# Edge words of a two-layer graph attention kernel made for four source tiles at a time in place of two

## The chip, the cores and the metric

The program runs on the 8 cores of one Trainium2 chip. Each core works on 2 of the 16 graphs, with no traffic between cores. The time is the device time of the slowest core in microseconds. An engine of a core takes its own instructions in order and waits on semaphores for the others: TensorE (PE), VectorE (DVE), ScalarE (ACT), GpSimd (POOL) and SyncE (SP).

## The reference, cut to what matters

Two layers of graph attention over 1024 nodes of 512 features with 8 heads of 64, each followed by a residual sum and a layer norm. For one layer:

```
h   = x @ W                                     # per head 64 columns
e   = leaky_relu(s1[i] + s2[j], 0.2)            # one score for each pair (i, j) and head
att = softmax(where(adj > 0, e, -inf), axis=j)
x   = layernorm(x + act(att @ h))               # act is relu in layer 0, nothing in layer 1
```

## The kernel before, in words

A *unit* is one layer of one graph: units 0 and 1 are layer 0 of graphs 0 and 1, units 2 and 3 layer 1 of them. A unit has 8 heads, so there are 32 heads (G = 0 to 31) in one stream. The exponential of a leaky ReLU of s1 + s2 is, on either side of zero, a product of a factor of i and a factor of j. So a head needs no exponential for each pair, but only the sign of s1 + s2 for each pair: the matrix `pos` marks the edges with a sum above zero and `neg` those below, both in fp8, and TensorE multiplies each with its own scaled copy of h (`y_parts`, in a high and a low fp16 part).

For a head, source nodes lie in 8 tiles of 128 (`T = 8`), each tile with 1024 target nodes.
- TensorE spreads the row of s over all partitions in PSUM (`rows_of_s`, `s_ps`).
- ScalarE writes the sign of each tile into `neg` (`sign_tile`, 8 instructions for a head), and the high parts of `y` into `y_parts` (`high_part`).
- VectorE turns signs into edges, CHUNK source tiles at a time, on int32 words of four fp8 values: `neg_edges` shifts the word of signs and ANDs it with the adjacency mask, `pos_edges` XORs the result with the mask. With CHUNK = 2 an instruction has 128 x 512 words, and a head has 4 pairs.
- GpSimd scales h (`scale_head`, `y`, two instructions), subtracts for a low part (`low_part_v`), and for the head before weights and adds the two sums (`combine`: `sums`, `o`).
- TensorE multiplies for each of 8 tiles of targets (`attend`, 8 + 8 matmuls into one of 4 accumulators), VectorE reads two accumulators with one instruction (`read_acc`, L781).

All is written out by hand as one stream for each engine, in 8 steps (`it`) for each head. In the steps of head G the signs, edges and `y_parts` of head G + 1 are made: ScalarE has tiles 0 and 1 at step 0, tile 2 at step 2, tiles 3 and 4 at step 3, and 5, 6, 7 at steps 4, 5, 6, with `high_part` at steps 1 and 2. VectorE has the edge pairs at steps 1, 3, 4 and 6 (`EDGES_AT`). Within a step its order is `weights` (step 0), `neg_edges`, `low_part_q` (step 4), a statistic of the layer norm, `read_acc` (steps 1, 3, 5, 7), `pos_edges`, `add_residual` (step 6), and other work. TensorE waits for the edges only at the first tile of targets of a head, ahead of the first source tile of each chunk:

```
if it == 0 and k == 0 and t % CHUNK == 0:
    pe.wait_ge(edges, NCHUNK * G + t // CHUNK + 1)
```

and for the read of an accumulator four tiles back. Between these TensorE and ScalarE prepare the next unit at fixed steps: transposes of x, projections of 256 columns and their scores (TURN, PROJECT, PROJECT_HIGH), in heads 1 to 5 and in pieces of 5, 6, 7, 0 and 1; and in heads 5 to 7 a guard for the exponents (`guard_a` to `guard_c`) that goes to and fro between VectorE and TensorE. In unit 0 VectorE also has the masks, the score weights and the row statistics of graph 1. FILL adds the mean for nodes without neighbours (L832) in heads 4, 5 and 7; NORM and APPLY are the layer norm of the unit before.

Of the kernel before, what the change touches and what calls it, by code (L numbers as in the profile page):

```python
# [50 lines left out]
TOP = 2.0 ** 15  # L51
SLACK = 1.03
LEAST = 2.0 ** -100
CHUNK = 2
NCHUNK = T // CHUNK
PAIR = 2
PAIRS = T // PAIR
# [12 lines left out]
def gat_two_layers(nc, x, adj, W0, att0, b0, W1, a1, a2, ident_in, select_in, out):  # L70
    ctx = ExitStack()
    with ctx:
# [180 lines left out]
        def graph(u):  # L253
            return u % B
# [4 lines left out]
        def signs_by_act(G, tiles):  # L259

            return T * G + min(tiles, T - V_SIGNS) if G == 0 else T * G + tiles - V_SIGNS
# [369 lines left out]
        def _(dve):  # L631
# [113 lines left out]
            def edge_words(G, c):  # L745
                tiles = slice(c * CHUNK, (c + 1) * CHUNK)
                return (b[:, tiles, :].bitcast(int32) for b in (neg[G % 2], pos[G % 2], mask[graph(G // H)]))

            def neg_edges(G, c):

                n32, _, m32 = edge_words(G, c)
                dve.wait_ge(signed, signs_by_act(G, CHUNK * (c + 1)))
                if G == 0 and CHUNK * (c + 1) > T - V_SIGNS:
                    dve.wait_ge(signed_v, min(V_SIGNS, CHUNK * (c + 1) - (T - V_SIGNS)))
                if G % H == 0 and G < B * H and c == 0:
                    dve.wait_ge(mask_copied, T * (G // H + 1))
                nc.vector.scalar_tensor_tensor(n32, n32, SIGN_TO_EDGE, m32, ALU.logical_shift_right,  # L757
                                               ALU.bitwise_and).then_inc(neg_made, 1)

            def pos_edges(G, c):  # L760

                n32, p32, m32 = edge_words(G, c)
                dve.wait_ge(neg_made, NCHUNK * G + c + 1)
                nc.vector.tensor_tensor(p32, n32, m32, ALU.bitwise_xor).then_inc(edges, 1)  # L764
# [21 lines left out]
            def weights(G, tiles, step):  # L786

                u, h = divmod(G, H)
                q, k = graph(u), G % 2
                ct = tiles.stop - tiles.start  # L790
                up = uvpq[q][:, 0:2, tiles, h:h + 1].rearrange("p k t a -> p t (k a)")
                terms, d, r = den_terms[k][:, tiles, :], den[k][:, tiles, :], inv[k][:, tiles, :]
                dve.wait_ge(acc_read, (T * G + tiles.stop) // 2)
                nc.vector.tensor_tensor(terms, sums[k][:, tiles, :, K], up, ALU.mult).then_inc(dens, 1)
                dve.wait_ge(dens, step + 1)
                nc.vector.scalar_tensor_tensor(d, terms[:, :, 0:1], TINY, terms[:, :, 1:2], ALU.max, ALU.add)\
                  .then_inc(dens, 1)
                dve.wait_ge(dens, step + 2)
                nc.vector.reciprocal(r, d).then_inc(dens, 1)
                if h == 0:  # L800

                    nc.vector.tensor_scalar(empty[q][:, :, :], d, TINY, None, ALU.is_equal).then_inc(empties, 1)
                dve.wait_ge(dens, step + 3)
                nc.vector.scalar_tensor_tensor(alpha_beta[k][:, tiles, :, 0], up, bound[q][:, 0:1],  # L804
                                               r.to_broadcast([P, ct, 2]), ALU.mult, ALU.mult).then_inc(dens, 1)
# [35 lines left out]
            def norm_aggregate(u, t):  # L841
                dve.wait_ge(normed, 2 * (T * u + t) + 1)
                nc.vector.bn_aggr(mv[:, t, :], stats[:, t, :]).then_inc(normed, 1)
# [60 lines left out]
                    low_part_q(0)  # L904
                pos_edges(0, c)

            EDGES_AT = {1: 0, 3: 1, 4: 2, 6: 3}
            for u in range(UNITS):
                prep, ends = u + 1 < UNITS, u > 0
                for h in range(H):  # L910
# [3 lines left out]
                    for it in range(T):  # L914
                        s = T * h + it
                        if G > 0 and it == 0:
                            weights(G - 1, slice(0, T), 4 * (G - 1))
                        if ahead and it in EDGES_AT:
                            neg_edges(G + 1, EDGES_AT[it])
                        if ahead and it == 4:  # L920
# [5 lines left out]
                        if norm is not None:  # L926
                            norm_aggregate(u - 1, norm)
                        if ahead and it in EDGES_AT:
                            pos_edges(G + 1, EDGES_AT[it])
                        if G > 0 and it == (LAST_RESIDUAL_AT if last else RESIDUAL_AT):  # L930
# [35 lines left out]
        def _(pe):  # L966
# [27 lines left out]
            def attend(G, it):  # L994
# [7 lines left out]
                for k, edge in enumerate((pos[G % 2], neg[G % 2])):  # L1002
                    for t in range(T):
                        if it == 0 and k == 0 and t % CHUNK == 0:
                            pe.wait_ge(edges, NCHUNK * G + t // CHUNK + 1)
# [198 lines left out]
```

## Time and profile before

| | us |
|---|---|
| three runs: median, lowest, highest | 598.57, 597.41, 598.97 |
| the profiled execution: its time | 598.57 |
| its span (core 6, the slowest) | 596.5 |
| spans of the eight cores | 590.9 to 596.5 |
| VectorE busy | 520.8 (87%) |
| TensorE busy, weight loads | 453.6 (76%), 397.1 |
| ScalarE busy | 364.9 (61%) |
| GpSimd busy | 327.6 (55%) |

The granted clock of TensorE was 0.91 to 0.92 on all eight cores. The span runs from the first to the last instruction of a core; the 2.1 us between it and the time lie around it. About 75 us pass before the first head's products, and about 27 us behind the last head's edges. Rows below are of core 6; in a row of a timeline stand the start (us from the span's start), the duration, and in brackets the idle time of the engine before it and what ended that.

### The profile page before, as it was taken

How to read it: one execution, taken by the hardware profiler on the slowest of the kernel's cores; microseconds unless marked ns; L12 is line 12 of the kernel's file. 1: busy time of each engine (PE TensorE's matmuls, PEld its weight loads, DVE VectorE, ACT ScalarE, POOL GpSimd, SP SyncE). 2: the span in 40 equal slices, each digit the busy share in tenths (PEclk: the TensorE clock that was granted, in tenths of full speed). 3: DMA queues.
4: the chain of work that ended last, by engine and by line, in shares of the span. 5: the costliest groups of instructions: out<-in, count | busy, mean ns of one | idle time of the engine just before them, and what ended most of it. 6: DMA issues, size and time to landing. Idle time of an engine off the chain costs nothing.

```text
span 596.4 us, 12107 instructions; the slowest of 8 cores (590.9 to 596.5 us)
## 1 busy us (share of the span) xinstructions
PE 453.6 (76%) x4990; PEld 397.1 (67%) x4990; DVE 520.8 (87%) x851; ACT 364.9 (61%) x490; POOL 327.6 (55%) x291
## 2 busy tenths in 40 slices
PE   3597586988687878799969686999979786676760
PEld 2476475877576777588859575887768675565660
DVE  1656889999997989997997989997989899989995
ACT  1221766665483657788764766897746577876603
POOL 1021565462454765977454777865547759775432
PEclk9698789898797989899998999999989898978885
DMA  8993060120000000000000000000000001000003
GB/s 174 292 142 49 2 89 1 19 37 2 0 2 0 2 2 1 1 1 1 3 1 2 1 1 1 2 2 1 2 1 2 1 2 72 36 37 1 2 1 141
DMA packets 14790, 16.83 MB, mean 28 GB/s; under 512 B 7056, under 2 KB 8208, under 8 KB 14736
## 3 DMA queue, kind: packets, MB, share of 16 engines
q1 hardware_dynamic: 10720, 11.08, 6.6%
q0 software_dynamic: 2304, 4.20, 4.9%
q10 hardware_dynamic: 1712, 0.79, 0.6%
q8 instruction: 39, 0.64, 0.5%
q14 instruction: 15, 0.12, 0.1%
HBM read 16.06 MB, written 4.19 MB: 34 GB/s over the span
## 4 chain that ended last, share of the span: by engine, by line
DVE 59%; PE 20%; issue 6%; ACT 5%; DMA 5%; POOL 5%; SPq 0%; ACTq 0%; POOLq 0%; DVEq 0%
DVE neg L757 15%; DVE pos L764 13%; DVE sums L781 9%; PE acc L1006 8%; DVE xs L832 6%; PE wide L1042 4%; ACT neg L497 3%; DVE y_parts L770 3%; DMA xs<-in_x 3%; PE wide L1054 3%; DMA adj_rows<-in_adj 2%; DVE mask L664 2%; PE acc L1042 1%; DVE stats L839 1%; DVE xs L815 1%
## 5 line engine op out<-in xcount | busy, mean ns | idle before, releaser
L497 ACT ACTIVATE neg<-s_ps,sd 128x1024 fp8e4<-128x1024 f32 x253 | 268.1, 1126 | 58.6 <-PE s_ps L982 58.6
L1006 PE MATMUL acc<-y_parts,pos 128*128 128x130 f16 x2048 | 176.3, 229 | 71.7 <-DVE sums L781 36.4
L1006 PEld LDWEIGHTS acc<-y_parts,pos 128*128 128x128 fp8e4 x2048 | 140.2, 102 | 100.1 <-DVE sums L781 49.9
L1006 PE MATMUL acc<-y_parts,neg 128*128 128x130 f16 x2048 | 172.3, 229 | 0.0
L1006 PEld LDWEIGHTS acc<-y_parts,neg 128*128 128x128 fp8e4 x2048 | 139.8, 103 | 0.0
L757 DVE SCALAR_TENSOR_TENSOR neg<-neg,mask 128x512 int32<-128x512 int32 x128 | 120.4, 940 | 15.2 <-ACT neg L497 15.1
L404 POOL TENSOR_TENSOR sums<-sums,alpha_beta 128x1024 f32<-128x1024 f32 x31 | 69.0, 2225 | 108.3 <-DVE alpha_beta L804 108.3
L764 DVE TENSOR_TENSOR pos<-neg,mask 128x512 int32<-128x512 int32 x128 | 123.9, 968 | 1.2
L391 POOL TENSOR_TENSOR y<-h_ones,uvpq 128x520 f32<-128x520 f32 x64 | 86.7, 1364 | 43.4 <-DVE y_parts L770 30.7
L781 DVE TENSOR_REDUCE sums<-acc 128x260 f32<-128x520 f32 x128 | 88.1, 688 | 12.3 <-PE acc L1006 12.3
L1042 PE MATMUL wide<-weight,xT 128*128 128x256 f32 x192 | 53.1, 425 | 0.0
L1054 PE MATMUL wide<-weight,xT 128*128 128x272 f32 x192 | 51.5, 413 | 0.0
L563 ACT ACTIVATE xs<-xs,shift,rstd 128x512 f32<-128x512 f32 x32 | 24.6, 825 | 37.6 <-POOL shift L421 37.6
L408 POOL TENSOR_TENSOR o<-sums 128x512 f32<-128x512 f32 x31 | 44.1, 1424 | 2.4
L397 POOL TENSOR_TENSOR y_parts<-y,y_parts 128x520 f16<-128x520 f32 x32 | 44.8, 1401 | 0.0
L505 ACT ACTIVATE y_parts<-y 128x520 f16<-128x520 f32 x64 | 41.9, 654 | 2.4 <-POOL y L391 2.3
L1042 PEld LDWEIGHTS wide<-weight,xT 128*128 128x128 f32 x192 | 39.3, 215 | 5.7
L1054 PEld LDWEIGHTS wide<-weight,xT 128*128 128x128 f32 x192 | 36.5, 200 | 6.5
L832 DVE SCALAR_TENSOR_TENSOR xs<-h_mean,empty,xs 128x512 f32<-128x512 f32 x32 | 37.7, 1187 | 0.1
L535 ACT ACTIVATE h_ones<-wide 128x256 f32<-128x256 f32 x24 | 9.5, 396 | 42.7 <-PE wide L1042 42.3
L436 POOL TENSOR_TENSOR h_sum<-h_sum,h_ones 128x512 f32<-128x512 f32 x24 | 34.0, 1418 | 2.2 <-POOL h_sum L436 1.7
L343 POOL DMA_DIRECT2D adj_rows<-in_adj x16 | 9.1, 570 | 44.9 <-PE s_ps L1018 37.5
(129 smaller groups left out, 454.1 us busy)
## 6 DMA issues: line engine op xcount, KB each, us to landing
xs<-in_x SPq DMA_DIRECT2D x8, 512.0 KB, 11.2
adj_rows<-in_adj POOLq DMA_DIRECT2D x16, 256.0 KB, 9.0
out_x<-xs SPq DMA_DIRECT2D x8, 512.0 KB, 2.8
weight<-in_W SPq DMA_DIRECT2D x8, 128.0 KB, 5.7
weight<-in_W ACTq DMA_DIRECT2D x1, 512.0 KB, 6.2
weight<-in_W SPq DMA_DIRECT2D x1, 512.0 KB, 16.7
att_vec<-in_a SPq DMA_DIRECT2D x2, 256.0 KB, 8.8
att_vec<-in_att ACTq DMA_DIRECT2D x1, 256.0 KB, 17.0
```

What stands on the lines that cost most here:

```text
L391: nc.gpsimd.tensor_tensor(y[:, k], h_ones[q][:, :, h, :], factor, ALU.mult).then_inc(scaled, 1)
L397: nc.gpsimd.tensor_tensor(yp[:, 0, :, 1, :], y[:, 0], yp[:, 0, :, 0, :], ALU.subtract).then_inc(lo_v, 1)
L404: nc.gpsimd.tensor_tensor(s[:, :, :, 0:K], s[:, :, :, 0:K], factor, ALU.mult).then_inc(weighted, 1)
L408: nc.gpsimd.tensor_tensor(o[G % 2][:, :, :], s[:, :, 0, 0:K], s[:, :, 1, 0:K], ALU.add)\
L497: nc.scalar.activation(neg[G % 2][:, t, :], s_ps[:, :], ACT.Sign, bias=sd[graph(u)][:, t, H + h:H + h + 1], saturate=False).then_inc(signe ...
L757: nc.vector.scalar_tensor_tensor(n32, n32, SIGN_TO_EDGE, m32, ALU.logical_shift_right, ALU.bitwise_and).then_inc(neg_made, 1)
L764: nc.vector.tensor_tensor(p32, n32, m32, ALU.bitwise_xor).then_inc(edges, 1)
L781: nc.vector.tensor_reduce(sums[G % 2][:, it - 1:it + 1], acc_banks[:, first:first + 2, 0:2 * W2] .rearrange("p a (k s c) -> p a k c s", k= ...
L832: nc.vector.scalar_tensor_tensor(x_t, h_mean[q][:, :], empty[q][:, t, :], x_t, ALU.mult, ALU.add)\
L1006: last = nc.tensor.matmul(acc[it % ACCS][:, k * W2:(k + 1) * W2], edge[:, t, cols], y_parts[G % 2][:, k, t].rearrange("p s c -> p (s c)"), ...
L1042: last = nc.tensor.matmul(high_bank(u, t)[:, 0:HALF], xT_block(u, t, k), weight[layer(u)][:, k, HIGH], start=(k == 0), stop=(k == F - 1))
L1054: last = nc.tensor.matmul(low_bank(u, t)[:, cols], xT_block(u, t, k), weight[layer(u)][:, k, cols], start=(k == 0), stop=(k == F - 1))
```

## The change

CHUNK goes from 2 to 4, so an edge instruction has 128 x 1024 words, a head has 2 pairs in place of 4, and the program 64 + 64 edge instructions in place of 128 + 128. The pairs stand at steps 2 and 6. The first needs the signs of tiles 0 to 3, the second those of 4 to 7, and TensorE waits ahead of source tiles 0 and 4 in place of 0, 2, 4 and 6.

```
-CHUNK = 2
+CHUNK = 4
 NCHUNK = T // CHUNK
...
-            EDGES_AT = {1: 0, 3: 1, 4: 2, 6: 3}
+            EDGES_AT = {2: 0, 6: 1}
```

The order of TensorE, ScalarE, GpSimd and SyncE is the same in both; VectorE's is not. In head 0 of unit 1 or 2 (they read alike) VectorE has, before, from the last step of `weights` on:

```order
L804 SCALAR_TENSOR_TENSOR alpha_beta<-uvpq,bound,inv 128x16
L757 SCALAR_TENSOR_TENSOR neg<-neg,mask 128x512
L781 TENSOR_REDUCE sums<-acc 128x260
L764 TENSOR_TENSOR pos<-neg,mask 128x512
L757 SCALAR_TENSOR_TENSOR neg<-neg,mask 128x512
L781 TENSOR_REDUCE sums<-acc 128x260
L764 TENSOR_TENSOR pos<-neg,mask 128x512
L757 SCALAR_TENSOR_TENSOR neg<-neg,mask 128x512
L770 TENSOR_TENSOR y_parts<-y,y_parts 128x8x65
L764 TENSOR_TENSOR pos<-neg,mask 128x512
L781 TENSOR_REDUCE sums<-acc 128x260
L757 SCALAR_TENSOR_TENSOR neg<-neg,mask 128x512
```

and in the changed kernel at the same place:

```order
L804 SCALAR_TENSOR_TENSOR alpha_beta<-uvpq,bound,inv 128x16
L781 TENSOR_REDUCE sums<-acc 128x260
L757 SCALAR_TENSOR_TENSOR neg<-neg,mask 128x1024
L764 TENSOR_TENSOR pos<-neg,mask 128x1024
L781 TENSOR_REDUCE sums<-acc 128x260
L770 TENSOR_TENSOR y_parts<-y,y_parts 128x8x65
L781 TENSOR_REDUCE sums<-acc 128x260
L757 SCALAR_TENSOR_TENSOR neg<-neg,mask 128x1024
L764 TENSOR_TENSOR pos<-neg,mask 128x1024
```

The first edge pair now stands behind the first read of the accumulators, not around it, and each `pos` stands directly behind its `neg`. In head 6 of units 0 to 2, where the guard of the next unit is made (`d_maxT`, `d_diag`, `d_top` go between VectorE and TensorE), VectorE has, before:

```order
L757 SCALAR_TENSOR_TENSOR neg<-neg,mask 128x512
L781 TENSOR_REDUCE sums<-acc 128x260
L764 TENSOR_TENSOR pos<-neg,mask 128x512
L699 TENSOR_REDUCE d_maxT<-misc 128x1
L701 TENSOR_SCALAR d_diag<-ident,d_maxT 128x9
L708 COPY d_top<-misc 128x9
L757 SCALAR_TENSOR_TENSOR neg<-neg,mask 128x512
```

and in the changed kernel:

```order
L781 TENSOR_REDUCE sums<-acc 128x260
L699 TENSOR_REDUCE d_maxT<-misc 128x1
L701 TENSOR_SCALAR d_diag<-ident,d_maxT 128x9
L757 SCALAR_TENSOR_TENSOR neg<-neg,mask 128x1024
L764 TENSOR_TENSOR pos<-neg,mask 128x1024
L708 COPY d_top<-misc 128x9
```

`d_maxT` and `d_diag` moved ahead of the first edge pair, and `d_top` stands behind it.

## Rows read from the trace of the kernel before

**Rows 1.** The page, part 4: VectorE's and other lines' shares of the chain.
```profile
DVE neg L757 15%; DVE pos L764 13%; DVE sums L781 9%; PE acc L1006 8%; DVE xs L832 6%; PE wide L1042 4%; ACT neg L497 3%; DVE y_parts L770 3%; DMA xs<-in_x 3%; PE wide L1054 3%; DMA adj_rows<-in_adj 2%; DVE mask L664 2%; PE acc L1042 1%; DVE stats L839 1%; DVE xs L815 1%
```
**Rows 2.** VectorE's groups: line, shapes, count; busy us, mean ns; idle us before.
```profile
L764 DVE TENSOR_TENSOR pos<-neg,mask 128x512 int32<-128x512 int32 x128 | 124.0, 969 | 1.2
L757 DVE SCALAR_TENSOR_TENSOR neg<-neg,mask 128x512 int32<-128x512 int32 x128 | 119.3, 932 | 15.0 <-ACT neg L497 15.0
```
**Rows 3.** Single lines: duration ns as min/median/max, first and last start.
```profile
L757 DVE SCALAR_TENSOR_TENSOR neg<-neg,mask x128: 657/685/2146, 69.0 to 567.7; 128x512 int32<-128x512 int32 x128
...
L637 DVE TENSOR_TENSOR xT<-weight,att_vec x8: 1215/1224/2117, 21.2 to 145.4; 128x1024 f32<-128x1024 f32 x8
...
L404 POOL TENSOR_TENSOR sums<-sums,alpha_beta x31: 1898/2281/2352, 96.3 to 571.4; 128x1024 f32<-128x1024 f32 x31
```
**Rows 4.** VectorE's waits: us in total, times, longest.
```profile
DVE neg L757 <- ACT neg L497: 15.0, 14, 2.1
DVE sums L781 <- PE acc L1006: 12.1, 14, 1.9
```
**Rows 5.** Timeline of VectorE in unit 2 head 0.
```profile
343.16 0.68 DVE L757 SCALAR_TENSOR_TENSOR neg<-neg,mask 128x512 int32<-128x512 int32 x1
344.16 0.70 DVE L781 TENSOR_REDUCE sums<-acc 128x260 f32<-128x520 f32 x1 [0.32 <-PE acc L1006]
344.77 1.38 DVE L764 TENSOR_TENSOR pos<-neg,mask 128x512 int32<-128x512 int32 x1
347.68 1.06 DVE L757 SCALAR_TENSOR_TENSOR neg<-neg,mask 128x512 int32<-128x512 int32 x1 [1.53 <-ACT neg L497]
...
355.52 0.69 DVE L764 TENSOR_TENSOR pos<-neg,mask 128x512 int32<-128x512 int32 x1
```
**Rows 6.** Timeline of ScalarE in the same head: five signs, tiles 2 to 6.
```profile
346.54 5.13 ACT L497 ACTIVATE neg<-s_ps,sd 128x1024 fp8e4<-128x1024 f32 x5
```
**Rows 7.** Timeline of GpSimd in the same head.
```profile
343.32 2.28 POOL L404 TENSOR_TENSOR sums<-sums,alpha_beta 128x1024 f32<-128x1024 f32 x1 [3.50 <-DVE alpha_beta L804]
...
347.06 1.13 POOL L397 TENSOR_TENSOR y_parts<-y,y_parts 128x520 f16<-128x520 f32 x1
348.15 1.63 POOL L436 TENSOR_TENSOR h_sum<-h_sum,h_ones 128x512 f32<-128x512 f32 x1
```
**Rows 8.** Timeline of VectorE: the second `neg` of unit 2 heads 3 and 4.
```profile
393.49 1.41 DVE L757 SCALAR_TENSOR_TENSOR neg<-neg,mask 128x512 int32<-128x512 int32 x1 [0.38 <-ACT neg L497]
...
408.14 0.69 DVE L757 SCALAR_TENSOR_TENSOR neg<-neg,mask 128x512 int32<-128x512 int32 x1 [2.08 <-ACT neg L497]
```
**Rows 9.** Timeline of VectorE in unit 3 head 6.
```profile
560.58 1.78 DVE L764 TENSOR_TENSOR pos<-neg,mask 128x512 int32<-128x512 int32 x1
562.28 1.58 DVE L757 SCALAR_TENSOR_TENSOR neg<-neg,mask 128x512 int32<-128x512 int32 x1
...
568.46 0.69 DVE L764 TENSOR_TENSOR pos<-neg,mask 128x512 int32<-128x512 int32 x1
```
**Rows 10.** Timeline of GpSimd in the same head.
```profile
559.53 2.28 POOL L404 TENSOR_TENSOR sums<-sums,alpha_beta 128x1024 f32<-128x1024 f32 x1 [3.50 <-DVE alpha_beta L804]
561.89 1.42 POOL L408 TENSOR_TENSOR o<-sums 128x512 f32<-128x512 f32 x1
```
**Rows 11.** Timeline of VectorE in unit 2 head 6, the guard.
```profile
438.15 0.74 DVE L701 TENSOR_SCALAR d_diag<-ident,d_maxT 128x9 f32<-128x9 f32 x1
...
446.11 0.70 DVE L781 TENSOR_REDUCE sums<-acc 128x260 f32<-128x520 f32 x1 [1.89 <-PE acc L1006]
```
**Rows 12.** Timeline of TensorE in the same head.
```profile
438.95 0.39 PE L1072 MATMUL misc<-d_diag,ones 128*128 128x9 f32 x2 [3.71 <-DVE d_diag L701]
...
440.12 3.63 PE L1042 MATMUL wide<-weight,xT 128*128 128x256 f32 x8
```
**Rows 13.** Busy us by stretch (PE, PEld, DVE, ACT, POOL), granted clock: unit 3 head 5.
```profile
541.70:557.30 15.60, 11.38 (x130) 10.12 (x130) 15.43 (x24) 7.38 (x9) 8.10 (x5) 0.78 0.01 2
```

## The prediction

> **What bounds the kernel now.** I read the chain that ended last, then VectorE's groups, then its waits, then single heads. A *head* here runs from the end of the last `pos` of one head (the *mark*) to the end of the last `pos` of the next. VectorE is busy 87% of the span, and the two edge instructions and the accumulator reads carry the largest shares of the chain [rows 1]. The reader should see three things. First, an edge instruction has a floor of 0.66 us but a mean of 0.93 to 0.97 [rows 2, 3], so of 243 us for 256 of them some 75 us are not work. Second, VectorE waits little for others: 15.0 us in 14 places for ScalarE's signs and 12.1 us in 14 places for TensorE's accumulators [rows 4]. Third, TensorE begins each head only when the last `pos` is there (the last chunk holds it), so a later mark is a longer kernel.
>
> Where the 75 us come from is seen in two heads. In unit 2 head 0 GpSimd's `sums` runs until 345.60, and the `pos` that started at 344.77 ends at 346.15, 0.55 behind it [rows 5, 7]. In unit 3 head 6 `pos` ends at 562.36, `o` (issued at 561.89) ends at 563.31, 0.95 later, and the `neg` issued at 562.28 ends at 563.86, again 0.55 behind [rows 9, 10]. So instructions with two SBUF inputs and GpSimd's run one after the other, and whoever has waited longer goes first; reads of PSUM run beside GpSimd. The Trainium skill, SBUF — State Buffer, section Who interferes with whom, says that this pair of ports is an exclusive lock held for the whole instruction. By that rule the trace agrees: the 0.55 is what is left of 0.66 once the lock is free.
>
> **The change part by part.**
>
> *Fewer, longer instructions.* 256 become 128 of twice the columns. Free of waits, an independent edge instruction costs 0.60 from start to start: the floor of 0.66 to 0.68 less the 0.08 by which the next one starts ahead of its end (the `neg` at 562.28 against the end of `pos` at 562.36) [rows 9]. The nearest row for the new size is L637, the same kind of instruction on 128x1024: floor 1.215 [rows 3], so 1.13 to 1.14 from start to start. Each pair merged saves 2 x 0.60 - 1.13 = 0.07; 128 times 0.07 is 9 us. Against this stand the 31 heads, in each of which one more `pos` now follows its own `neg` directly and must await its end (0.03 behind it instead of 0.08 before it): 31 x 0.11 = 3.4 us. Net **-5.5 us**.
> The Trainium skill, VectorE: DVE Perf Modes, section on the TRN2 errata, says that a fixed cost is paid once per instruction, (N+151)/0.96 ns for an fp32 tensor_tensor. By it the floors would be 691 and 1224 ns and the 128 dropped instructions would save 128 x 0.157 = 20 us; by the rows, whose overlap hides most of that, 9.
>
> *The wait for the signs.* The first `neg` of a head needed signs of tiles 0 and 1; now it needs 0 to 3, and stands behind the first accumulator read. In unit 2 head 0 tile 3's sign is the second of the five from 346.54, so it ends at 347.65 [rows 6], and the second old `neg` began right there, at 347.68 after 1.53 idle [rows 5]. Until then the old order had the first `neg` and `pos` to do, in 343.16 to 346.15; the new one has only the read. Queued behind the waiting `neg` on VectorE are its `pos`, the second and third read, on which TensorE's last four tiles of the head and its first of the next depend, and the low part, on which GpSimd's second `y` depends. I lay that head again, with the rows' durations. TensorE's first read is there at 344.16, plus 0.1, since TensorE has now held four tiles rather than two: read 344.25 to 344.95. `sums` runs undisturbed, 343.32 + 1.90 [rows 3, 7] = 345.22; `o` (an estimate of 1.1, by the 1.13 of the difference of the same size) and the difference [rows 7] until 347.6. Then `h_sum` has the lock (its floor is an estimate, 1.17, from 1.63 less the wait) until 348.77. The `neg` is ready at 347.8 with tile 3, and ends at 348.77 + 0.55 + 0.53 = 349.85 (0.53: the 512 more columns, by the two floors). GpSimd has waited since 348.9, so its second `h_sum` goes next, to 350.9; `pos` ends at 351.98; GpSimd's `y`, 0.95, at 352.93; read, the low part (352.93 + 0.55 = 353.48), read to 354.1; the other `y` to 354.6; `neg` 355.7; `pos` + 1.24 = 356.95. The mark was at 355.52 + 0.69 = 356.21 [rows 5]: **+0.7**.
>
> The other kinds of heads laid again in the same way (units 1 and 2 repeat one another):
> - head 1: the sign of tile 3 is early, GpSimd's normalisation falls on the first `neg`: +0.2.
> - head 2: GpSimd comes out of head 1 later, so its `y`, and with it the signs, come 0.8 later: +1.0.
> - head 3: tile 3's sign, on which the second `neg` began at 393.49 [rows 8], now starts the first; GpSimd's two `y` now fall in front of the last pair: +2.1.
> - head 4: idle before tile 3 was already 2.08 [rows 8], and is some 2.7: +0.5, as GpSimd has finished by then and `pos` is free.
> - head 5: +0.2.
> - head 6, where the next unit's guard is made: TensorE idles 3.71 for `d_diag` [rows 12], which stands behind the first `pos` at 438.15 [rows 11]. It now stands in front of the first `neg`, about 2 us earlier; the projection behind it takes 3.63 [rows 12] or, at the full clock, half of it (an estimate), and the read that waited 1.89 at 446.11 [rows 11] comes 0.6 to 2.3 earlier: -1.4.
> - head 7: -0.8, since its `fill` instructions no longer meet `sums`.
> That is +2.5 for a unit, +5.0 for units 1 and 2. In unit 3 no projections delay the signs: head 0 +0.7, 1 +0.2, 2 +0.5, 3 0, 4 +0.6, 5 +0.2; head 6, without any wait on signs, is a clean test of locks alone: there `neg` would end at 562.5, `pos` at 564.5, the last pair at 569.1, where it ends at 569.15 [rows 9]: -0.1. Sum +2.1. In unit 0 masks, score weights and row statistics fill every gap, so heads 0 to 5 give the fixed cost alone, -0.2 each; heads 6 and 7 as above: -3.4.
> The start: the first `neg` waits for a fourth sign and two pairs follow at once: +0.1. SP, the DMA queues and the order on ScalarE, GpSimd and TensorE are not moved.
>
> *The sum:* 5.0 + 2.1 - 3.4 + 0.1 = +3.8 us, fixed cost and locks included. The profiled execution took 598.57, which is the median of the runs too, with a span of 596.5. So 602.4.
>
> **Rivals.**
> 1. *Waits on the lock fall with the number of instructions.* For it: half of the edge instructions are free today (the median is 0.685, near the floor) [rows 3], so a wait is a matter of meeting, and 128 would meet 37 us less. Against: in the heads laid again a longer instruction makes GpSimd wait, and GpSimd then goes in front of the `pos` behind it; the sum of both engines' turns stays. Priced: -37 for the locks, -5.5 fixed, +28 for the gaps before signs and reads that stay (about 1.2 us in 23 heads): 584.
> 2. *No change*: within 0.3%, about what a measurement of this kernel can tell from none. The heads' gains and losses are each of the size of my error in laying them: 598.5.
> 3. *Slower by much: TensorE's clock.* Its wait at the mark grows by about 1 us in heads 2 to 5. In unit 3, where it waits longest, head 5 shows a granted clock of 0.78 [rows 13], so part of it at 1.2 GHz. If that comes to heads 2 to 5 of units 1 and 2, the projection in front of tile 3's sign costs 3.63 in place of half of it [rows 12], and each of the eight marks moves 1.6: +13, so 615. It decides from the point where the head shows a clock well under 1.
> 4. *The change does not do what it says*: if 1024 columns cost more than the sum of the two halves. L637's floor of 1.215 speaks against it; I give it nothing of its own.
>
> **How the numbers follow.** Forecast, slower by 0.3 to 1.5%: 0.40, at 602.4. Rival 3 and other losses beyond that: 0.15. Same: 0.20. Rival 1 and lesser gains: 0.25. So faster 0.25, same 0.20, slower 0.55. The range leaves out a tenth at either end: below, half of rival 1's cases, so 585; above, it takes in rival 3 at 615. By the parts' bounds it is about as wide: head 6 can give 0.6 or 2.3 (3 times), the heads with late signs 0 to 2 (11 times).
>
> **What would show it.** VectorE's wait for signs before `neg`: 15.0 us now, 25 to 40 if right. The edge instructions' mean against the floor of 1.215: about 0.5 above it if the lock waits stay per turn, about 0.28 if rival 1 holds. TensorE's wait for `d_diag` in head 6: about 1.8 in place of 3.71. Heads 3 of units 1 and 2 longer by about 2 us, heads 6 and 7 shorter. The granted clock of units 1 and 2 unchanged. I would be wrong if the longer instructions let GpSimd finish early in each head, so that the second pair always runs free, or if ScalarE's signs came sooner because VectorE's reads do.

## The result, and the profile after

The changed kernel takes 610.71 us (median of 4 runs, 606.88 to 611.57); the kernel before took 598.51 in the runs beside it. The ratio is **1.0194, with a 95% interval of 1.0148 to 1.0240**: 12 us slower. The forecast was 602.4, slower, with a range of 585 to 615; the sign held and the range held, but the loss is three times the +3.8 of the sum.

From the page of the changed kernel: its span and busy time by engine, then VectorE's and other lines' shares of the chain of waits, to be read against [rows 1].

```profile
span 609.5 us, 11978 instructions; the slowest of 8 cores (601.4 to 609.5 us)
...
PE 466.8 (77%) x4990; PEld 409.4 (67%) x4990; DVE 499.3 (82%) x723; ACT 365.2 (60%) x490; POOL 341.9 (56%) x291
...
DVE neg L757 13%; DVE pos L764 11%; PE acc L1006 9%; DVE sums L781 7%; PE wide L1054 6%; ACT neg L497 6%; DVE xs L832 4%; DMA xs<-in_x 3%; DVE y_parts L770 3%; PE wide L1042 3%; ACT y_parts L505 2%; DVE mask L664 2%; POOL y_parts L397 1%; PE acc L1054 1%; PE acc L1042 1%
```

The edges' shares of the chain fell (15 and 13% to 13 and 11%); those of the signs (`ACT neg L497`) and of the projection (`PE wide L1054`) went from 3 to 6% each. VectorE is busy 82% of the span, where it was 87%: it does less and waits more. Its groups (columns as in [rows 2]) and its waits (us, times, longest):

```profile
L764 DVE TENSOR_TENSOR pos<-neg,mask 128x1024 int32<-128x1024 int32 x64 | 108.4, 1694 | 1.9
L757 DVE SCALAR_TENSOR_TENSOR neg<-neg,mask 128x1024 int32<-128x1024 int32 x64 | 98.1, 1534 | 40.3 <-ACT neg L497 40.3
```

```profile
DVE neg L757 <- ACT neg L497: 40.3, 23, 2.8
DVE sums L781 <- PE acc L1006: 24.1, 14, 3.3
```

The edge instructions take 206.5 us (108.4 + 98.1) where they took 243.3 [rows 2]: 36.8 less. Many of these durations overlapped, as an independent instruction starts 0.08 us ahead of the end of the one in front [rows 9], so VectorE's busy time fell by only 21.5 (520.8 to 499.3). The two waits take 64.4 where they took 27.1 [rows 4]: 37.3 more. VectorE saved 21.5 and waited 37.3 longer; the difference, 15.8, is of the size of the 13.0 between the two spans.

One head shows where. VectorE in unit 2 head 3, where the mark is at 394.77 (to be read against [rows 8], where the same head's second old `neg` is):

```profile
395.30 0.69 DVE L781 TENSOR_REDUCE sums<-acc 128x260 f32<-128x520 f32 x1
...
400.24 0.70 DVE L781 TENSOR_REDUCE sums<-acc 128x260 f32<-128x520 f32 x1 [2.72 <-PE acc L1006]
...
402.82 1.23 DVE L757 SCALAR_TENSOR_TENSOR neg<-neg,mask 128x1024 int32<-128x1024 int32 x1 [1.79 <-ACT neg L497]
...
404.78 1.19 DVE L764 TENSOR_TENSOR pos<-neg,mask 128x1024 int32<-128x1024 int32 x1
...
407.72 1.69 DVE L757 SCALAR_TENSOR_TENSOR neg<-neg,mask 128x1024 int32<-128x1024 int32 x1
409.44 1.98 DVE L764 TENSOR_TENSOR pos<-neg,mask 128x1024 int32<-128x1024 int32 x1
```

ScalarE in the same head, where tile 3's sign is the first of the last row's four:

```profile
399.31 0.18 ACT L526 ACTIVATE sd<-wide 128x16 f32<-128x16 f32 x1 [4.06 <-PE wide L1054]
...
401.65 4.15 ACT L497 ACTIVATE neg<-s_ps,sd 128x1024 fp8e4<-128x1024 f32 x4
```

TensorE in the same head; then the granted clock of this head (the column before the last two):

```profile
394.83 0.41 PE L1006 MATMUL acc<-y_parts,pos 128*128 128x130 f16 x4 [2.12 <-DVE pos L764]
...
395.65 3.62 PE L1054 MATMUL wide<-weight,xT 128*128 128x272 f32 x8
```

```profile
394.80:411.40 16.60, 14.52 (x154) 12.63 (x154) 11.88 (x19) 12.36 (x19) 9.32 (x9) 0.90 0.00 1
```

And TensorE and the granted clock of the same head in the kernel before:

```profile
387.29 0.29 PE L1006 MATMUL acc<-y_parts,pos 128*128 128x130 f16 x2 [0.88 <-DVE pos L764]
...
387.89 2.05 PE L1054 MATMUL wide<-weight,xT 128*128 128x272 f32 x8
```

```profile
387.20:401.00 13.80, 12.74 (x154) 11.46 (x154) 12.89 (x24) 12.59 (x20) 9.94 (x9) 1.00 0.01 1
```

TensorE waited 2.12 us at the mark, where it had waited 0.88; its next projection of eight matmuls took 3.62 in place of 2.05, the granted clock of the head is 0.90 in place of 1.00, so part of it ran at 1.2 GHz. Behind the projection come, on TensorE, the next accumulators (VectorE waits 2.72 for them) and, on ScalarE, the copies of what was projected (`sd` waits 4.06 for it), behind which tile 3's sign stands in its order (VectorE waits 1.79 more), and so both pairs. The head takes 16.65 us where it took 13.76.

The heads of unit 2 in us from mark to mark on the slowest core of each run, worked out from the ends of the last `pos`; the four right-hand columns are experiments told below:

| head | predicted | before | after | filler | early signs | steps 3, 6 | early signs, steps 3, 5 |
|---|---|---|---|---|---|---|---|
| 0 | +0.7 | 15.11 | 15.07 | 15.06 | 14.06 | 16.24 | 14.05 |
| 1 | +0.2 | 15.87 | 17.55 | 17.54 | 15.41 | 16.50 | 15.47 |
| 2 | +1.0 | 15.16 | 16.77 | 15.85 | 16.07 | 16.43 | 16.00 |
| 3 | +2.1 | 13.76 | 16.65 | 14.97 | 13.86 | 13.97 | 13.81 |
| 4 | +0.5 | 15.21 | 17.18 | 15.63 | 15.84 | 15.52 | 15.62 |
| 5 | +0.2 | 15.58 | 16.66 | 15.69 | 15.70 | 15.68 | 16.20 |
| 6 | -1.4 | 16.94 | 15.34 | 16.12 | 15.32 | 15.52 | 14.79 |
| 7 | -0.8 | 18.64 | 17.25 | 17.26 | 16.18 | 16.19 | 16.79 |
| sum | +2.5 | 126.27 | 132.47 | 128.12 | 122.44 | 126.05 | 122.73 |

The cores of the changed kernel differ: unit 2 takes 129.9 to 132.5 us on the eight, where it took 126.2 to 126.8 before. By units, on the slowest core, the change gave +2.4 (unit 0), +4.5, +6.2 and +2.8 us, against -3.4, +2.5, +2.5 and +2.1 in the sum. The start came out 2.6 shorter and the end 0.2, which makes the 13.0 between the two spans; the start differs from core to core, and I put no part of that down to the change.

### The profile page after: what moved, and what is told of

Read it like the earlier page. It is cut to its first block, busy times and chain, and to the rows that moved or that the text cites. A ratio compares the mean times of both kernels' runs of the same rounds, so it can differ in the third digit from the quotient of the medians.

```text
span 609.5 us, 11978 instructions; the slowest of 8 cores (601.4 to 609.5 us)
## 1 busy us (share of the span) xinstructions
PE 466.8 (77%) x4990; PEld 409.4 (67%) x4990; DVE 499.3 (82%) x723; ACT 365.2 (60%) x490; POOL 341.9 (56%) x291
## 4 chain that ended last, share of the span: by engine, by line
DVE 48%; PE 23%; ACT 10%; issue 8%; POOL 6%; DMA 3%; SPq 0%; ACTq 0%; POOLq 0%; DVEq 0%
DVE neg L757 13%; DVE pos L764 11%; PE acc L1006 9%; DVE sums L781 7%; PE wide L1054 6%; ACT neg L497 6%; DVE xs L832 4%; DMA xs<-in_x 3%; DVE y_parts L770 3%; PE wide L1042 3%; ACT y_parts L505 2%; DVE mask L664 2%; POOL y_parts L397 1%; PE acc L1054 1%; PE acc L1042 1%
## 5 line engine op out<-in xcount | busy, mean ns | idle before, releaser
L497 ACT ACTIVATE neg<-s_ps,sd 128x1024 fp8e4<-128x1024 f32 x253 | 267.8, 1123 | 68.4 <-PE s_ps L982 68.3
L1006 PE MATMUL acc<-y_parts,pos 128*128 128x130 f16 x2048 | 180.9, 232 | 84.1 <-DVE sums L781 41.0
L1006 PE MATMUL acc<-y_parts,neg 128*128 128x130 f16 x2048 | 177.1, 233 | 0.0
L757 DVE SCALAR_TENSOR_TENSOR neg<-neg,mask 128x1024 int32<-128x1024 int32 x64 | 98.1, 1534 | 40.3 <-ACT neg L497 40.3
L404 POOL TENSOR_TENSOR sums<-sums,alpha_beta 128x1024 f32<-128x1024 f32 x31 | 58.9, 1901 | 110.4 <-DVE alpha_beta L804 110.4
L391 POOL TENSOR_TENSOR y<-h_ones,uvpq 128x520 f32<-128x520 f32 x64 | 95.6, 1508 | 44.1 <-DVE y_parts L770 28.6
L764 DVE TENSOR_TENSOR pos<-neg,mask 128x1024 int32<-128x1024 int32 x64 | 108.4, 1694 | 1.9
L1054 PE MATMUL wide<-weight,xT 128*128 128x272 f32 x192 | 60.7, 469 | 0.0
L397 POOL TENSOR_TENSOR y_parts<-y,y_parts 128x520 f16<-128x520 f32 x32 | 54.8, 1713 | 0.0
L1054 PEld LDWEIGHTS wide<-weight,xT 128*128 128x128 f32 x192 | 42.0, 229 | 8.9
L1042 PEld LDWEIGHTS wide<-weight,xT 128*128 128x128 f32 x192 | 38.6, 210 | 7.7 <-ACT h_ones L535 2.1
L526 ACT ACTIVATE sd<-wide 128x16 f32<-128x16 f32 x28 | 5.5, 198 | 41.5 <-PE wide L1054 41.5
```

The lines of the kernel that those rows point to most:

```text
L391: nc.gpsimd.tensor_tensor(y[:, k], h_ones[q][:, :, h, :], factor, ALU.mult).then_inc(scaled, 1)
L397: nc.gpsimd.tensor_tensor(yp[:, 0, :, 1, :], y[:, 0], yp[:, 0, :, 0, :], ALU.subtract).then_inc(lo_v, 1)
L404: nc.gpsimd.tensor_tensor(s[:, :, :, 0:K], s[:, :, :, 0:K], factor, ALU.mult).then_inc(weighted, 1)
L497: nc.scalar.activation(neg[G % 2][:, t, :], s_ps[:, :], ACT.Sign, bias=sd[graph(u)][:, t, H + h:H + h + 1], saturate=False).then_inc(signe ...
L1006: last = nc.tensor.matmul(acc[it % ACCS][:, k * W2:(k + 1) * W2], edge[:, t, cols], y_parts[G % 2][:, k, t].rearrange("p s c -> p (s c)"), ...
L1042: last = nc.tensor.matmul(high_bank(u, t)[:, 0:HALF], xT_block(u, t, k), weight[layer(u)][:, k, HIGH], start=(k == 0), stop=(k == F - 1))
```

## The experiments

Three theories stood at the start. **Signs**: the first pair asks for four signs at once, and the fourth comes late; whatever makes it later costs the whole head. **Length**: the long instructions hold the lock they share with GpSimd longer, and the two engines' turns fall worse. **Clock**: the longer wait at the mark takes TensorE's clock away. Diffs are against the changed kernel, or where so named against the kernel before. Ratios are to the kernel before, timed in the same batch; its median was 596.91 to 601.98 in them, so the ratios and not the microseconds are compared with one another.

**Which half of the change costs?** One run leaves the first half of each head in two small pairs and merges only the second; one does the reverse.

```diff
-CHUNK = 4
+CHUNKS = [(0, 2), (2, 4), (4, 8)]
...
-            EDGES_AT = {2: 0, 6: 1}
+            EDGES_AT = {1: (0,), 3: (1,), 6: (2,)}
```

> Three pairs a head: tiles 0-1 at step 1, 2-3 at step 3 as in the kernel before, tiles 4-7 in one pair at step 6. Theory S (the loss comes from the first pair, which now waits for tile 3's sign behind the first read, and from TensorE's clock after the longer wait at the mark): within 596 to 601, the kernel before, with a sign wait of VectorE near 15 us. Theory L (longer instructions lose turns against GpSimd, so size itself is the loss): half of the 12 us, 603 to 606.

```diff
-CHUNK = 4
+CHUNKS = [(0, 4), (4, 6), (6, 8)]
...
-            EDGES_AT = {2: 0, 6: 1}
+            EDGES_AT = {2: (0,), 4: (1,), 6: (2,)}
```

> Three pairs a head: tiles 0-3 in one pair at step 2, tiles 4-5 at step 4, 6-7 at step 6. Theory S: most of the loss, 605 to 612, with a sign wait of VectorE near 40 us as in the changed kernel. Theory L: half of the 12 us, 603 to 606.

Measured: 1.0032 [0.9992, 1.0072] with the second half merged, 1.0272 [1.0188, 1.0356] with the first. VectorE's wait for signs is 12.3 us in the one and 43.8 in the other. The loss is in the first half, where the late sign is asked for. (In the second run the first pair also has no read between its `neg` and its `pos`; that is taken up below.)

**Place without size.** Four pairs of two tiles, at the places of the change, each waiting for the signs of all four tiles of its half.

```diff
-CHUNK = 4
+CHUNKS = [(0, 2), (2, 4), (4, 6), (6, 8)]
...
-                dve.wait_ge(signed, signs_by_act(G, CHUNK * (c + 1)))
+                tiles_in = 4 * (c // 2 + 1)
+                dve.wait_ge(signed, signs_by_act(G, tiles_in))
...
-            EDGES_AT = {2: 0, 6: 1}
+            EDGES_AT = {2: (0, 1), 6: (2, 3)}
```

> Four pairs a head of two tiles each, but at the steps of the changed kernel (two at step 2, two at step 6, neg neg pos pos) and with its wait for four signs before either. Only the size of the instructions differs from the changed kernel. Theory S: 608 to 616, as in the changed kernel or some 4 us more for 128 more fixed costs. Theory L: back to 598 to 602.

Measured: 1.0328 [1.0265, 1.0392], slower than any theory had it, with 38.0 us of waits for signs. The same places with short instructions are slower than with long ones by 1.3% (1.0328 / 1.0194), 8 us. So length is a gain, and that theory falls as the cause of the loss; place and wait are more than the whole of it. The Trainium skill, VectorE: DVE Perf Modes, Rules for kernel authors, says of chained operations to minimize their number; here the runs agree, with these 8 us for 128 instructions, close to the 9 that the prediction took from rows.

**The clock alone.** 24 matmuls of 128 columns into unused columns of an accumulator, put where TensorE waits at the mark in heads 2 to 5 of units 0 to 2. Nothing reads what they write.

```diff
+                        if it == 0 and k == 0 and t == 4 and 2 <= G % H <= 5 and G < H * (UNITS - 1):
+                            for _ in range(24):
+                                nc.tensor.matmul(acc[1][:, 2 * W2:2 * W2 + P], ident_b[:, :], select[:, 0, :],
+                                                 start=True, stop=True)
                         if it == 0 and k == 0 and t % CHUNK == 0:
```

> The changed kernel with 24 matmuls of 128 columns into unused columns of an accumulator bank, in heads 2 to 5 of units 0 to 2, ahead of TensorE's wait at the mark: they only keep TensorE busy there. Theory S with the clock as half of the loss: the projection at the head of these heads goes from about 3.6 back to 2.05 us, tile 3's sign comes about 1.6 us sooner, and 8 to 12 heads give back 1 to 1.6 us each: 596 to 603. If the clock carries nothing: 610 to 613.

Measured: 1.0100 [1.0060, 1.0140], between the two figures that were expected. TensorE in unit 2 head 3, where the added work is the first row (the projection's line is L1058 here), and the granted clock of this head:

```profile
388.83 1.50 PE L1006 MATMUL acc<-select,ident_b 128*128 128x128 bf16 x24
391.11 0.41 PE L1010 MATMUL acc<-y_parts,pos 128*128 128x130 f16 x4 [0.78 <-DVE pos L764]
...
391.82 2.05 PE L1058 MATMUL wide<-weight,xT 128*128 128x272 f32 x8
```

```profile
391.10:406.00 14.90, 14.18 (x178) 12.79 (x178) 11.86 (x19) 12.32 (x19) 9.31 (x9) 1.00 0.01 1
```

The clock stays at 1.00, the projection at 2.05, and heads 2 to 5 of unit 2 come down to +0.7, +1.2, +0.4 and +0.1 over before, against the +1.0, +2.1, +0.5 and +0.2 that I had laid at the full clock. In head 2 the comparison is uneven: the kernel before ran that projection slowly too (3.12 us, granted clock 0.89), and with the filler it takes 2.05. So work that does nothing gives back 0.9% of the kernel, half of the loss. The control is the same filler (16 matmuls, ahead of the last chunk's wait) in the kernel before:

```diff
+                        if it == 0 and k == 0 and t == 6 and 2 <= G % H <= 5 and G < H * (UNITS - 1):
+                            for _ in range(16):
+                                nc.tensor.matmul(acc[1][:, 2 * W2:2 * W2 + P], ident_b[:, :], select[:, 0, :],
+                                                 start=True, stop=True)
```

> The kernel before with 16 filler matmuls in heads 2 to 5 of units 0 to 2 ahead of TensorE's wait at the mark, a control for the filler in the changed kernel. In those heads of units 1 and 2 the projection already runs at the full clock (2.05 us), so the same time: ratio 0.997 to 1.005. A gain of over 0.5% would mean that the filler helps in another way than by the clock.

Measured: 1.0021 [1.0001, 1.0040]; head 3 of unit 2 takes 13.76, as before. Where the clock was up, filler has nothing to give. The expectation had it up in all these heads, which is wrong for head 2 of units 1 and 2 (3.03 and 3.12 us before). There the filler didn't raise it: in unit 2 the projection took 3.34 at 0.88, with no wait left at the mark.

**The signs alone.** ScalarE makes the signs of tiles 2 and 3 at the head's first step, ahead of its other work, with the change and without it.

```diff
-            SIGNS = {0: (0, 1), 2: (2,), 3: (3, 4), 4: (5,), 5: (6,), 6: (7,)}
+            SIGNS = {0: (0, 1, 2, 3), 3: (4,), 4: (5,), 5: (6,), 6: (7,)}
```

> The changed kernel with ScalarE's signs of tiles 2 and 3 moved up to step 0, ahead of its copies of TensorE's projections and of the high parts. Theory S: VectorE's wait for signs falls from 40 to under 10 us; the first edge pair then starts behind the first read, which TensorE's slow projection still holds up in some heads: 588 to 600, a ratio to the kernel before of 0.98 to 1.00. Rival M: the wait only moves, to the reads of TensorE's accumulators and to GpSimd, whose differences now wait for later high parts: ratio 1.01 to 1.02.

The same line in the kernel before:

> The kernel before (pairs of two tiles) with the signs of tiles 2 and 3 moved up to step 0. Its wait for signs, 15 us in 14 places, goes, and the high parts come 2 us later. Theory S: ratio 0.98 to 1.00, less gain than in the changed kernel. If longer instructions are worth nothing by themselves, this is no slower than the changed kernel with early signs.

And early signs with the filler of above:

> Early signs, as in the run before, and the 24 filler matmuls in heads 2 to 5. Theory S with the clock as a second, separate part: another 0.5 to 1% less than early signs alone, ratio 0.97 to 0.99. If the clock mattered only because it made tile 3's sign late: the same as early signs alone.

Measured: with the change **0.9860 [0.9818, 0.9901]**, without it 1.0019 [0.9985, 1.0053], with change and filler 0.9875 [0.9849, 0.9900]. VectorE's waits with the change and early signs:

```profile
DVE sums L781 <- PE acc L1006: 15.3, 19, 3.1
DVE neg L757 <- ACT neg L497: 12.9, 11, 1.8
```

The two waits fall from 64.4 us to 28.2, about what the kernel before had, while the long instructions stay: the change is then a gain of 1.4%. The wait for signs alone was expected under 10 and is 12.9. The signs' order is worth nothing to short pairs and 3.3% (0.9860 / 1.0194) to long ones. The filler now adds nothing, as there is nothing to give back: with early signs and no filler the granted clock of heads 2 to 5 in unit 2 is already 1.00 throughout. What a fallen clock would cost with early signs is therefore not shown. With the filler in both, late and early signs stand at 1.0100 and 0.9875, so 2.2% of the 3.3% do not come by the clock of those heads.

**The read between.** In the kernel before a read of the accumulators stood between some `neg` and its `pos`; the change put the first pair where none does. Moved by one step, it has the second read inside.

```diff
-            EDGES_AT = {2: 0, 6: 1}
+            EDGES_AT = {3: 0, 6: 1}
```

> The changed kernel with the first pair at step 3: its neg stands before the second read and its pos behind it. Theory S: the sign of tile 3 still sets where the neg begins, so 606 to 612, a ratio of 1.012 to 1.02. If the pos directly behind its neg (in front of which GpSimd takes its turn) carries the loss: half of it goes, 1.00 to 1.01.

Measured: 0.9949 [0.9926, 0.9972], faster than before and below every figure that was expected. VectorE's groups, and unit 2 head 3:

```profile
L764 DVE TENSOR_TENSOR pos<-neg,mask 128x1024 int32<-128x1024 int32 x64 | 99.2, 1549 | 1.1
```

```profile
393.71 1.23 DVE L757 SCALAR_TENSOR_TENSOR neg<-neg,mask 128x1024 int32<-128x1024 int32 x1 [1.00 <-ACT neg L497]
394.85 0.69 DVE L781 TENSOR_REDUCE sums<-acc 128x260 f32<-128x520 f32 x1
395.46 1.22 DVE L764 TENSOR_TENSOR pos<-neg,mask 128x1024 int32<-128x1024 int32 x1
```

The sign is still waited for (33.7 us in all), but `pos` costs 145 ns less on the average, 9.3 us for 64, and heads 3 to 5 of unit 2 keep a granted clock of 1.00. Two causes lie in this run, then: what stands between `neg` and `pos`, and the signs and the clock (VectorE's wait for signs is 6.6 us less). The next one takes the first by itself.

**A `pos` directly behind each `neg`, at the old size.** In the kernel before, sizes, steps and signs unchanged:

```diff
                         if ahead and it in EDGES_AT:
                             neg_edges(G + 1, EDGES_AT[it])
+                            pos_edges(G + 1, EDGES_AT[it])
...
-                        if ahead and it in EDGES_AT:
-                            pos_edges(G + 1, EDGES_AT[it])
```

> The kernel before with each pos moved directly behind its neg, at all four steps, and nothing else. If the turn that GpSimd takes between a neg and its pos costs time whatever the size: 3 more such places in each of 31 heads, some 10 us for the ends awaited and more for the turns, 608 to 622. If it costs nothing: 597 to 602.

Measured: **1.0282 [1.0262, 1.0301]**, 17 us for an exchange of neighbours. VectorE's groups, to be read against [rows 2]:

```profile
L764 DVE TENSOR_TENSOR pos<-neg,mask 128x512 int32<-128x512 int32 x128 | 159.2, 1244 | 4.4
L757 DVE SCALAR_TENSOR_TENSOR neg<-neg,mask 128x512 int32<-128x512 int32 x128 | 118.3, 924 | 9.5 <-ACT neg L497 9.5
```

`pos` went from 969 to 1244 ns, 35 us for 128, and `neg` stayed. VectorE's waits for signs and accumulators are smaller than before (9.5 and 6.3 us), so it isn't they that grew. Three of the four pairs of a head had something between `neg` and `pos` (a read twice, the low part once), which now stands behind the pair; that the reads come later is in the 17 us too. VectorE and then GpSimd in unit 2 head 3:

```profile
397.26 0.68 DVE L757 SCALAR_TENSOR_TENSOR neg<-neg,mask 128x512 int32<-128x512 int32 x1
397.98 2.27 DVE L764 TENSOR_TENSOR pos<-neg,mask 128x512 int32<-128x512 int32 x1
```

```profile
397.43 2.28 POOL L404 TENSOR_TENSOR sums<-sums,alpha_beta 128x1024 f32<-128x1024 f32 x1 [3.50 <-DVE alpha_beta L804]
```

GpSimd's `sums` is issued at 397.43, while `neg` runs. `pos` needs the end of `neg` (397.94) and begins 0.04 behind it; by then GpSimd has the lock, holds it until 399.71, and `pos` ends 0.54 later. The Trainium skill, SBUF — State Buffer, Who interferes with whom, says that the order of issue decides who blocks, not the shape; the trace agrees, with 2.27 us for an instruction that takes 0.69 when nothing is in its way [rows 5]. A read of the accumulators between the two runs beside GpSimd's turn, so `pos` waits for less of it; it is not free of it, as the mean of 969 with such reads against the floor of 0.66 shows.

**Both repairs together.** Early signs (the line of `SIGNS` as above) with the first pair around the second read, and then also the second pair one read earlier:

```diff
-            EDGES_AT = {2: 0, 6: 1}
+            EDGES_AT = {3: 0, 6: 1}
```

> The changed kernel with early signs of tiles 2 and 3 (ratio 0.986 alone) and the first pair at step 3, so that the second read stands between its neg and its pos (ratio 0.995 alone, against 1.019 without either). If the sign and the turn lost to GpSimd between neg and pos are two separate parts: ratio 0.965 to 0.98. If both only shorten the same wait: 0.983 to 0.995.

```diff
-            EDGES_AT = {2: 0, 6: 1}
+            EDGES_AT = {3: 0, 5: 1}
```

> As the run before, and the second pair at step 5, with the third read between its neg and its pos; its neg then needs tile 7's sign one read earlier. If the turn between neg and pos is worth as much there: another 0.5 to 1.5% less. If tile 7's sign comes too late for it: no gain, and VectorE's wait for signs is up again by 10 to 20 us.

Measured: 0.9869 [0.9852, 0.9886] and **0.9737 [0.9720, 0.9754]**. The first is no better than early signs alone: the two repairs overlap and don't add. In it `pos` is down to 1522 ns, but `neg`, 1573 with early signs alone, is up to 1749: by these means, what `pos` gained `neg` lost. The second, 581.17 us, beats the kernel before and the changed one. Its page and its groups:

```profile
span 579.3 us, 11978 instructions; the slowest of 8 cores (570.9 to 579.3 us)
...
PE 444.3 (77%) x4990; PEld 389.8 (67%) x4990; DVE 507.2 (88%) x723; ACT 365.5 (63%) x490; POOL 363.8 (63%) x291
```

```profile
L757 DVE SCALAR_TENSOR_TENSOR neg<-neg,mask 128x1024 int32<-128x1024 int32 x64 | 109.5, 1711 | 7.8 <-ACT neg L497 7.3
L764 DVE TENSOR_TENSOR pos<-neg,mask 128x1024 int32<-128x1024 int32 x64 | 97.5, 1524 | 0.0
```

VectorE is busy 88% again and waits 7.3 us for signs. Here both pairs stand around a read, the second around the third. Beside early signs alone, unit 2 is no shorter (122.73 and 122.44), but unit 0 takes 132.8 us in place of 138.7; why was not traced. How much the second pair's place is worth without early signs was not tried.

## Why the prediction was right in its sign and wrong in its size

The measured 610.71 lies inside the range but outside the forecast's own 0.3 to 1.5%, in the band of rival 3 and other losses, which had 0.15. Where a part came out near its figure, that was in places luck, as said below.

**Right: the sign wait as a cause.** Of 15.0 us I expected 25 to 40; it is 40.3. Taken away, the change is a gain. It is not the only cause: with the first pair one step on, 33.7 us of it stay and the loss is gone. Of the heads laid again at the full clock, the filler run bears out heads 4 and 5 to within 0.1 us and head 2 to 0.3, against its uneven base, and not head 3 (+1.2 for +2.1). One row was misread without harm: the five signs of [rows 6] are tiles 3 to 7 and not 2 to 6, since tile 2's is made alone at 340.34; tile 3's is the first of them, which is why it ends at 347.65, the time that the working used.

**Wrong: head 1 at +0.2, by an early sign.** In unit 2 it gave +1.7 (15.87 to 17.55). VectorE and then TensorE there:

```profile
367.18 2.89 DVE L757 SCALAR_TENSOR_TENSOR neg<-neg,mask 128x1024 int32<-128x1024 int32 x1 [1.63 <-ACT neg L497]
```

```profile
360.50 0.41 PE L1006 MATMUL acc<-y_parts,pos 128*128 128x130 f16 x4 [2.41 <-DVE pos L764]
...
362.89 2.83 PE L1042 MATMUL wide<-weight,xT 128*128 128x256 f32 x8
```

The sign was not early: `neg` waited 1.63 for it, as ScalarE's copy of the projection stands in front of it and the projection took 2.83, where it took 1.94 before. Then `neg` took 2.89 in place of 1.21, with GpSimd's `sums` in front of it (367.08 to 368.98). Head 0, at +0.7, gave 0.0 on this core.

**Right: the guard in head 6.** TensorE's wait for `d_diag` and the projection behind it, in unit 2 head 6:

```profile
450.54 0.39 PE L1072 MATMUL misc<-d_diag,ones 128*128 128x9 f32 x2 [1.84 <-DVE d_diag L701]
...
451.72 1.94 PE L1042 MATMUL wide<-weight,xT 128*128 128x256 f32 x8
```

1.84 for 3.71 [rows 12], with 1.8 forecast, and a projection at the full clock: 1.94, where it took 3.63. Heads 6 and 7 gave -1.6 and -1.4 for the -1.4 and -0.8 of the working.

**Wrong: the clock as a rival of its own, at 0.15.** The forecast kept the granted clock of units 1 and 2 unchanged and left the other case to rival 3; it fell from 0.96 to 0.92 in both. The heads that I had laid longer are the heads whose wait at the mark grows, so the two came together. Heads 2 to 5 of units 1 and 2 were to cost 7.6 us and cost 13.1. The case is not all or nothing, as I had it: unit 1 head 4 kept its clock and lost 0.4, unit 2 head 4 didn't and lost 2.0. The difference of 1.6 is rival 3's price of a head, paid in part of the heads. (Of rival 3's eight heads the two heads 2 had their slow projection before the change, so for them it was no new cost.)

**Wrong: unit 0 at -3.4.** It came out at +2.4. I had written that masks, score weights and row statistics fill every gap, so that a late sign is hidden; but they stand on VectorE too, and TensorE waits for one of them. Unit 0 head 3 (17.45 us, before 15.31), VectorE and then TensorE:

```profile
134.10 1.96 DVE L757 SCALAR_TENSOR_TENSOR neg<-neg,mask 128x1024 int32<-128x1024 int32 x1
136.10 1.98 DVE L764 TENSOR_TENSOR pos<-neg,mask 128x1024 int32<-128x1024 int32 x1
138.00 1.21 DVE L664 TENSOR_SCALAR mask<-misc 128x1024 fp8e4<-128x1024 bf16 x1
...
142.08 0.70 DVE L781 TENSOR_REDUCE sums<-acc 128x260 f32<-128x520 f32 x1 [1.65 <-PE acc L1006]
```

```profile
139.27 1.04 PE L1031 MATMUL misc<-ident,xs 128*128 128x128 f32 x4 [2.93 <-DVE mask L664]
```

The mask stands behind the whole first pair; TensorE waits 2.93 us for it, and the next accumulators come 1.65 too late for VectorE. In the run with the first pair one step on, mask and pair have changed places:

```profile
136.09 0.66 PE L1031 MATMUL misc<-ident,xs 128*128 128x128 f32 x4 [0.65 <-DVE mask L664]
```

TensorE waits 0.65, and the head takes 15.33. The heads 0 to 5 of this unit were to give -1.2 together and gave +5.2; only head 3 is traced to its cause here.

**Wrong: the price of one more `pos` behind its `neg`.** I put 0.11 us on each of 31 places, 3.4 us, for the end that must be awaited. The price is not that end alone: GpSimd's turn in the gap comes on top, with which the mean of `pos` went up by 275 ns. Three such places more in each head, 93 in all, cost 17 us, late reads included, where 0.11 for each would be 10; so some 5.7 for one place a head (an estimate: 17 / 3). The excess over the floor of 1.215 is 0.48 us for `pos` and 0.32 for `neg`, 51 us in all (206.5 - 128 x 1.215), where the prediction had some 75 before. That is a third less: neither the whole that the forecast kept (0.5 each) nor the half that rival 1 took (0.28). Rival 1 failed all the same, since the waits grew by 37.3.

**Half right: the gain of length.** The 9 us for dropped instructions is near the 8 of the run with short pairs at the same places, but that run differs in neighbours too (both `neg`, then both `pos`), so it shows the sign and no exact size.

**Near by luck: unit 3.** +2.8 for +2.1, but head 1 gave +1.7 for +0.2 and head 2 -0.5 for +0.5. Its head 6, the clean test of locks at -0.1, gave +0.8, since its first `neg` waited 2.08 us for a sign after all: the heads ahead of it had moved, and with them ScalarE.

What stays open: the 12 us can't be split into terms. Early signs alone are worth 20 us, one step alone 15, filler alone 6, and neither of the other two adds to early signs. How head 1's +1.7 in unit 2 divides between the late sign and GpSimd's turn was not tried; early signs take it away. Why the clock falls in one head and not in another is open as well.

## What to carry to other kernels

A merged instruction waits for the last of its operands: look at moving the producers' order together with the merge (here one line on ScalarE turned +1.9% into -1.4%). Between two dependent instructions of an engine that shares a lock try leaving one that doesn't need it, or the neighbour's whole instruction can come in between; here that was worth 2.8% in one kernel and nothing beside early signs in another. And when a wait grows by a microsecond on TensorE, don't price the wait alone: price the matmuls behind it at either level of the clock, since the length of the wait didn't tell here which it would be.

## What the runs showed of the hardware that I had not expected

A gap of 0.04 us between two dependent VectorE instructions is enough for a waiting GpSimd instruction to take its turn of 1.8 us (397.94 to 399.71): `pos` at 2.27 in place of 0.69, and 2.8% of the kernel by nothing but an exchange of neighbours, the later reads included.

TensorE's clock can differ between two heads with the same work. TensorE in unit 1 head 4 of the changed kernel, and the granted clock there:

```profile
280.58 0.41 PE L1006 MATMUL acc<-y_parts,pos 128*128 128x130 f16 x4 [1.83 <-DVE pos L764]
...
281.30 2.05 PE L1054 MATMUL wide<-weight,xT 128*128 128x272 f32 x8
```

```profile
280.50:296.20 15.70, 13.65 (x156) 11.88 (x156) 11.07 (x18) 11.82 (x19) 6.67 (x5) 1.00 0.00 1
```

The length of the wait doesn't tell which. Unit 2 head 3 of the same execution on core 4, to be read against the same head on core 5 above:

```profile
389.34 0.41 PE L1006 MATMUL acc<-y_parts,pos 128*128 128x130 f16 x4 [2.12 <-DVE pos L764]
...
390.06 2.05 PE L1054 MATMUL wide<-weight,xT 128*128 128x272 f32 x8
```

```profile
389.30:404.30 15.00, 12.85 (x154) 11.45 (x154) 11.96 (x19) 12.43 (x19) 9.32 (x9) 1.00 0.00 1
```

After the same 2.12 us of waiting the projection took 2.05 on core 4 at a granted clock of 1.00 and 3.62 on core 5 at 0.90, and the head 14.98 and 16.65 us: the same instructions, 1.67 us apart. In the run with early signs and steps 3 and 5, unit 2 head 2, a projection took 3.68 behind a wait of 0.51. And 1.50 us of matmuls whose output nobody reads, put into the wait of twelve heads, shortened the kernel by 0.9%.
